# A second PSUM bank for the sums of heads, taken from the scores, with new orders of work

### What is the reference?

```python
scores = jnp.einsum('bhqd,bhkd->bhqk', q, k) / jnp.sqrt(HD)      # 16 graphs, 12 heads, 512 x 512
scores = scores + beta * adj_e
scores = jnp.where(adj_e > 0, scores, -9000000000000000.0)
probs = jax.nn.softmax(scores, axis=-1)
out = jnp.einsum('bhqk,bhkd->bhqd', probs, v)
```

```python
u = u_left * adj_tri + u_left * diag_mask + u_right * jnp.swapaxes(adj_tri, 1, 2)
delta_exp_u = jnp.exp(u) * adj
attention = delta_exp_u / (jnp.sum(delta_exp_u, axis=2, keepdims=True) + 1e-10)
ctx = jnp.matmul(attention, h_lin)
h = jax.nn.relu(_layer_norm(ctx, ln_a[l], ln_b[l]))
```

### Which lines change?

One PSUM bank moves from the scores to the sums. Scores have three banks in place of four, so the `qk` of a unit waits for the low half of the unit three before. The sums of heads alternate between two banks by group of four units, so the first `pv` of a group waits for the copy of the group before last. The order strings of all five engines are new in every kind of turn in which they mix streams; the operations, their shapes and their number stay as they were.

```diff
-SCORES = 4
+SCORES = 3
@@ ORDERS, TENSOR (the other engines' strings are replaced in the same way)
         'turn': (
-            "K2 F1 K1 F1 K1 G2 F2 G1 K1 F1 K1 G1 F1 G1 F1 K1 G1 F2 K1 G2 K1 F2 G1 K2 F1 K1 F1 G2 F1 K1 F1 K2 "
...
+            "F1 K4 G2 K1 F2 G1 F1 K1 G1 F1 G1 F1 G1 F1 K1 F1 G1 K1 G1 K1 F2 K1 G1 F1 K1 G1 F1 K1 F1 G1 K3 F1 "
...
         'last': (
-            "K2 G1 K1 F2 K1 G1 K1 F1 K1 F1 K1 F1 K1 F2 G1 F2 K3 F3 K3 F1 K1 F1 K2 F1 K1 F5 K3 F1 K3 F3 K2 F1 "
-            "K2 F5 K1 F2 K1 F1 K2 F1 K1 F1 K2 F1 K1 F2 K3 F2 K1 F2 K3 F3 K2 F3 K11"
+            "F1 K3 G1 K1 F2 K1 F2 K2 F2 K1 G1 F1 K1 F2 K3 F2 K1 F2 K2 F1 K2 F2 K2 F1 K1 F1 G1 F3 K1 F1 K2 F1 "
+            "K2 F3 K3 F1 K1 F2 K1 F1 K1 F1 K1 F1 K2 F1 K1 F3 K2 F1 K2 F1 K1 F2 K1 F1 K1 F1 K2 F1 K1 F1 K1 F1 "
+            "K2 F2 K8"
...
-        heads_out = bank("heads_out")
+        heads_out = [bank("heads_out0"), bank("heads_out1")]
...
                 if c == 0:
-                    need(pe, summed, s // GROUP)
+                    need(pe, summed, s // GROUP - 1)
...
-                    nc.tensor.matmul(heads_out[:, cols], pT[:, s % TURNED, j, :], v_sb[:, j, h, :],
+                    nc.tensor.matmul(heads_out[s // GROUP % 2][:, cols], pT[:, s % TURNED, j, :], v_sb[:, j, h, :],
                                      start=(j == 0), stop=False)
-                    last = nc.tensor.matmul(heads_out[:, high], pT[:, s % TURNED, NB + j, :], v_sb[:, j, h, HD:],
+                    last = nc.tensor.matmul(heads_out[s // GROUP % 2][:, high], pT[:, s % TURNED, NB + j, :], v_sb[:, j, h, HD:],
                                             start=False, stop=(j == NB - 1))
...
                 nc.scalar.copy(sums[:, r % 2, :, :].rearrange("p h c -> p (h c)"),
-                               heads_out[:, 0:GROUP * V_COLS]).then_inc(summed, 1)
+                               heads_out[r % 2][:, 0:GROUP * V_COLS]).then_inc(summed, 1)
```

More of the change, by code:

```diff
@@ L222 @@
         -1: (
-            "X1 H1 X2 A1 H2 A11 H1 A2 H1 A3 H1 A2 H1 A1 X1 A6 X1 A3 H2 X1"
+            "X1 H1 X2 A1 H2 A4 H1 A10 H1 A2 X1 H1 X1 A4 H1 A1 X1 H2 A7"
         ),
         0: (
-            "B5 P1 B16 A1 B1 P1 A2 B3 A2 B1 A7 B1 A1 B3 A1 B1 X1 B2 A4 Q2 A4 Q1 A3 Q1 A1 Q2 A3 X2"
+            "B12 P1 B10 A1 B1 A1 B2 A4 B1 A6 B3 P1 A3 B3 A1 B1 A1 Q1 A1 X2 Q1 A4 Q2 A3 X1 Q1 A1 Q1 A3"
         ),
         'turn': (
[5 rows of a table removed]
[6 rows of a table added]
         ),
         'drain': (
[5 rows of a table removed]
[5 rows of a table added]
         ),
         'last': (
[3 rows of a table removed]
[4 rows of a table added]
         ),
@@ L249 @@
         -1: (
-            "H1 A1 H2 A15 H1 A4 H1 A1 H1 A7 H3"
+            "H2 A1 H1 A9 H1 A10 H1 A1 H1 A7 H3"
         ),
         0: (
-            "B21 A1 B3 A1 B1 A2 B1 A2 B1 A2 B1 A3 B1 A2 B1 A2 B1 A4 B3 Q2 A6 Q4 A3"
+            "B24 A1 B1 A3 B1 A2 B1 A2 B1 A2 B1 A1 B1 A2 B1 A6 B3 Q1 A1 Q1 A4 Q1 A1 Q3 A3"
         ),
         'turn': (
[6 rows of a table removed]
[6 rows of a table added]
         ),
         'drain': (
[5 rows of a table removed]
[5 rows of a table added]
         ),
         'last': (
[4 rows of a table removed]
[4 rows of a table added]
         ),
@@ L278 @@
         -1: (
-            "X3 A1 J2 A2 J2 A8 X1 A1 X2"
+            "X3 A1 J1 A1 J1 A2 J2 A7 X2 A1 X1"
         ),
         0: (
-            "B1 P1 B2 P1 B8 P1 B2 A1 B2 J1 A1 B1 J1 A2 J1 B1 P1 A1 J1 A6 X1 V1 A1 V1 X2 V2"
+            "B4 P1 B1 J1 B6 P1 J1 P1 B2 A1 B3 J2 A3 B1 A7 V2 X1 A1 X1 V2 P1 X1"
         ),
         'turn': (
-            "P1 M1 P2 M1 N1 B1 P1 M1 B4 N1 B5 J1 B1 M3 J1 B4 A1 B2 A2 M1 J1 A2 M1 J1 A6 M1 X1 P1 M2 V1 A1 P1 "
-            "N1 V1 M1 P1 N1 V1 X1 V1 X1 P1"
+            "M1 P2 N1 P1 B1 P1 B4 M1 B1 N1 B5 M2 B1 J1 B2 M1 B2 A1 J2 B1 A2 M1 J1 M1 A2 M1 A3 X1 A2 V1 A1 M1 "
+            "P1 M1 P1 M1 A1 V1 N1 M1 P1 N1 V1 P1 V1 X2"
         ),
         'drain': (
-            "P1 M1 P1 N1 P2 M1 B1 N1 B3 M2 B7 M2 B1 M2 B4 P1 B1 M1 P1 M1 P1 M1 N1 M1 N1 V4 P1"
+            "P2 M1 B1 N1 P1 M1 P1 B2 N1 M1 B4 M1 B4 M3 B5 P1 M1 B1 M1 V1 M1 V1 M1 N1 V1 P1 M1 N1 P2 V1"
         ),
         'last': (
-            "M1 P1 N1 P2 M1 P1 N1 M9 N1 M1 N1 M1 N1 M1 N1"
+            "P2 M1 P2 N1 M2 N1 M8 N1 M1 N1 M1 N1 M1 N1"
         ),
@@ L296 @@
         -1: (
-            "X1 H1 X2 H3 J3 X1 J1 H1 X1 H4 X1 H1"
+            "X1 H1 X2 H4 J2 H1 J2 X1 H2 X2 H2"
         ),
         0: (
-            "X1 P1 R1 J4 P1 S1 X1 S1 X1 G1 P1 S1 G1 S1"
+            "P1 J1 R1 P1 X1 J2 X1 J1 X1 P1 S3 G2 S1"
         ),
         'turn': (
-            "X1 K3 P1 G1 K5 G1 K5 N1 K1 J1 K2 J1 K5 S1 K1 N1 S1 K1 X1 R1 G1 K3 J1 K2 G1 K2 J1 K6 P1 K3 P1 K2 "
-            "X1 S2 K1 G1 K1 P1 G1 K3 S2 N1 K1 N1 K1"
+            "P1 K2 G1 K1 G1 K6 X1 K5 N1 K2 J1 K1 J1 K1 S1 K2 N1 K2 S1 R1 K3 G1 K2 J2 K1 G1 K6 X1 K2 P1 K4 P1 "
+            "K1 S1 X1 K3 S1 K2 P1 G2 K1 S2 N2 K1"
         ),
         'drain': (
-            "K1 P1 K1 G1 K4 G1 K4 N1 K3 N1 K5 R1 K4 S2 K1 G1 K3 G1 K8 P1 K8 P1 K1 P1 S2 K1 G2 S1 N1 K2 S1 K2 "
-            "N1"
+            "K4 P1 K2 G2 K6 N1 K2 N1 K2 R1 K4 S1 K4 S1 G1 K2 G1 K8 P1 K5 P1 K5 S1 P1 S1 G1 K2 G1 S2 K2 N2"
         ),
         'last': (
-            "K3 G1 P1 K3 S1 K6 G1 K3 N1 K4 S1 K5 G1 K2 G1 K16 N1 K8 N4"
+            "K3 P1 K4 G1 K1 S1 G1 K9 G1 K1 S1 K8 G1 K24 N6"
         ),
```

### Where does the old version spend its time?

How to read it: one execution, slowest core, us unless ns; L and a number is a source line. 1 busy time by engine, 2 the same in 40 slices (tenths; PEclk the granted TensorE clock), 3 DMA queues, 4 the chain that set the end, 5 groups by cost and what they waited for, 6 DMA issues and landing times.

```text
span 1989.5 us, 49802 instructions
## 1 busy us (share of the span) xinstructions
PE 1875.7 (94%) x17472; PEld 1266.2 (64%) x17472; DVE 1748.0 (88%) x4174; ACT 1619.4 (81%) x3034; POOL 1277.1 (64%) x1691
## 2 busy tenths in 40 slices
PE   7799999999999999999999999999999999999764
PEld 4466666766666676666667666666766666676432
DVE  3447999999999998999999999999999999999887
ACT  4447797988979798897979889797988979888775
POOL 4463676767667676766767676676766667675442
PEclk9899999999999999999999999999999999999765
DMA  5207999999999999999999999999998999999899
GB/s 184 83 20 145 185 196 195 188 191 180 199 192 197 194 188 186 181 198 197 191 200 188 183 182 197 201 191 199 186 182 182 201 198 191 192 182 186 171 200 177
DMA packets 942873, 361.94 MB, mean 182 GB/s; under 512 B 823968, under 2 KB 917920, under 8 KB 942624
## 3 DMA queue, kind: packets, MB, share of 16 engines
q1 hardware_dynamic: 942624, 358.77, 90.9%
HBM read 119.54 MB, written 37.75 MB: 79 GB/s over the span
## 4 chain that ended last, share of the span: by engine, by line
PE 65%; DVE 14%; ACT 7%; issue 5%; DMA 5%; POOL 2%; SPq 0%; DVEq 0%; ACTq 0%; POOLq 0%
PE work L671 43%; PE scores L795 6%; DMA pT<-p_split 5%; PE work L742 4%; PE heads_out L809 4%; PE work L744 3%; PE work L743 3%; DVE scores L1120 3%; DVE p_split L1126 2%; PE heads_out L811 2%; ACT scores L929 1%; DVE xb_lo L1103 1%; ACT p_split L938 1%; DVE qk_split L1009 1%; DVE v_sb L1110 1%
## 5 line engine op out<-in xcount | busy, mean ns | idle before, releaser
L929 ACT ACTIVATE scores<-scores,neg_max 128x512 f32<-128x512 f32 x768 | 509.7, 673 | 83.9 <-DVE neg_max L1120 82.1
L1120 DVE CUSTOM_DVE_ANT_0 scores<-scores,bias 128x512 f32<-128x512 f32 x768 | 526.4, 694 | 35.3 <-PE scores L795 31.8
L1126 DVE SCALAR_TENSOR_TENSOR p_split<-scores,p_split 128x512 f16<-128x512 f32 x768 | 514.1, 680 | 44.1 <-ACT p_split L938 42.5
L938 ACT ACTIVATE p_split<-scores 128x512 f16<-128x512 f32 x768 | 450.3, 603 | 13.9 <-DMA pT<-p_split 5.9
L795 PE MATMUL scores<-k_stack,q_stack 96*128 96x512 f16 x768 | 281.9, 394 | 28.0 <-DVE p_split L1126 25.1
L809 PE MATMUL heads_out<-v_sb,pT 128*128 128x66 f16 x3072 | 266.7, 194 | 35.0 <-DMA pT<-p_split 23.2
L809 PEld LDWEIGHTS heads_out<-v_sb,pT 128*128 128x128 f16 x3072 | 222.8, 99 | 90.2 <-DMA pT<-p_split 27.1
L811 PE MATMUL heads_out<-v_sb,pT 128*128 128x34 f16 x3072 | 256.3, 181 | 0.0
L811 PEld LDWEIGHTS heads_out<-v_sb,pT 128*128 128x128 f16 x3072 | 204.7, 97 | 55.0 <-issue 5.5
L742 PE MATMUL work<-hl_hi,e_hi 128*128 128x386 f32 x512 | 193.6, 378 | 10.9 <-POOL e_lo L1248 10.9
L1286 POOL TENSOR_TENSOR heads<-sums 128x128 f32<-128x128 f32 x192 | 94.9, 494 | 136.4 <-ACT sums L944 134.0
(11 more groups left out here) (128 smaller groups left out, 5783.6 us busy)
## 6 DMA issues: line engine op xcount, KB each, us to landing
qk_dram<-qk_split SPq DMA_DIRECT2D x96, 256.0 KB, 3.0
q_stack<-qk_dram SPq DMA_DIRECT2D x144, 128.0 KB, 3.5
k_stack<-qk_dram SPq DMA_DIRECT2D x144, 128.0 KB, 3.0
adjT_sb<-in_adjT SPq DMA_DIRECT2D x64, 256.0 KB, 3.0
bias<-in_adj SPq DMA_DIRECT2D x64, 256.0 KB, 3.2
xT_stage<-in_xT SPq DMA_DIRECT2D x48, 256.0 KB, 3.2
rows<-in_x SPq DMA_DIRECT2D x16, 768.0 KB, 6.2
pT<-p_split SPq DMA_TRANSPOSE x768, 3.6
```

Source lines behind the costliest of these rows:

```text
L929: nc.scalar.activation(scores[s % SCORES][:, :], scores[s % SCORES][:, :], ACT.Exp, bias=neg_max[:, s % UNITS:s % UNITS + 1], scale=-1.0). ...
L938: nc.scalar.mul(p_split[:, s % SPLITS, 0, :], scores[s % SCORES][:, :], P_SCALE).then_inc(p_hi_done, 1)
L1120: nc.vector.tensor_tensor_reduce(out=scores[s % SCORES][:, :], in0=scores[s % SCORES][:, :], in1=bias[:, i, :], scale=-1.0 / SCORE_SCALE, ...
L1126: nc.vector.scalar_tensor_tensor(out=p_split[:, s % SPLITS, 1, :], in0=scores[s % SCORES][:, :], scalar=P_SCALE, in1=p_split[:, s % SPLITS ...
```

### How long did it take before?

| | before |
|---|---|
| median of three runs | 1991.02 us (1990.74 to 1994.17) |
| profiled execution | 1991.21 us, span 1989.5 us |
| TensorE matmul busy | 1875.7 us, 94% |
| VectorE busy | 1748.0 us, 88% |
| ScalarE busy | 1619.4 us, 81% |
| GpSimd busy | 1277.1 us, 64% |
| DMA, main queue | 90.9% of 16 engines |

### Did it help?

Slower: a run takes 0.51% more time than it did.

The changed kernel takes 2001.08 us (median of five runs, 1999.57 to 2004.58) against 1991.02 us: 0.51% slower, ratio 1.0051 with a 95% interval of 1.0039 to 1.0062. The profiled execution took 2001.99 us, its span is 2000.3 us.

A forecast was written before the change was run, and what follows sets the result against it. The prediction took TensorE to set the pace through the middle of the run. From 1991 us it took 4 us for the new orders and nil for the two bank changes together, giving 1987 us, range 1973 to 2004 us.

The forecast's parts named there:

- TensorE sets the pace in the turns: From 1000 to 1700 us TensorE is busy 689.60 of 700 us at full clock, VectorE 651.10 us.
- A unit holds its bank for 2.64 us, and that must more than double before TensorE stops: Scores banks: four passes hold one for 2.64 us; three banks allow 7.1 us between uses, four allow 9.4 us.
- TensorE waited 0.2 us for a scores bank, so the bound is not felt: Between 300 and 1830 us TensorE waited only 0.2 us for a free scores bank, so losing one is not felt there.
- After 1830 us the two banks are worth nothing together: Last scores: most of 9.4 us copy waits go, scores-bank waits of 24.9 us may grow 8 us; together nil.
- The new orders win 4 us of TensorE's idle time: From 300 to 1830 us, better orders can win at most about 23 us of TensorE's idle time; 4 us was credited.
- The way to the other side: With three banks, VectorE queueing reaches TensorE every turn, 1 us in each of 14, giving 2005 us; chance of slower 0.34.

### Why was the prediction wrong?

It forecast 1987 us, 4 us faster; the kernel became 10 us slower, 2001.08 us. The main cause that the runs show is the missing fourth scores bank: it had been in use, and under the new orders TensorE waits for one of the three that are left. A turn takes 116.92 us where it took 116.21 us, 8.5 us in the twelve middle turns. About half of the loss is this waiting. With VectorE's second pass replaced by one of nearly the same length that does not read the bank, the change cost 7.3 us in all (1997.16 against 1989.87 us), and its last product of the layers' context rows began 9.0 us later; with the bank given back one pass earlier as well, 4.3 of these 9.0 us returned, and the kernel took 1992.42 us. The other half stands at other waits of the new orders. That the orders had to be so because a bank was missing is argued from one run: moving the banks under nearly the old orders cost 671 us.

- **TensorE sets the pace in the turns: right.** It kept 98.8% busy at the full clock, and the loss shows as 6536 matmuls in 700 us in place of 6583.
- **A unit holds its bank for 2.64 us, and that must more than double before TensorE stops: this step failed.** The 2.64 us were four medians of pass lengths. A bank is held from the score matmul to the end of the low half, the queueing between the passes included, and that is 7.7 us on average in the kernel before (16.1 us at the longest). Three banks allow 7.1 us at a unit every 2.36 us, so the average unit already held its bank longer than that.
- **TensorE waited 0.2 us for a scores bank, so the bound is not felt: the reading failed.** No wait with four banks says nothing on three. In that same trace 250 of 528 score matmuls started before the bank of the unit three earlier was free. This could have been read ahead, by setting starts of score matmuls against ends of low halves.
- **After 1830 us the two banks are worth nothing together: right in sum.** TensorE's wait for a scores bank grew from 24.9 to 36.9 us, by 12 us where 8 were forecast, its wait for the copy of the sums fell from 9.4 to 3.8 us, and what follows the last context-row product took 142.8 us before and 142.4 us after.
- **The new orders win 4 us of TensorE's idle time: this failed in sign.** They cut TensorE's stalls (the time between the starts of two matmuls beyond the usual) before the products with the values from 0.90 to 0.06 us a turn and those before transposes from 1.50 to 1.06 us. They brought 0.83 us before score matmuls, 0.53 us of it right behind a bank's release and 0.3 us before the first score matmul of a graph, and 0.58 and 0.74 us more before layer products and context rows. Even with the waits for the bank taken away the last context-row product began 4.7 us later than in the kernel before with the same replaced pass (1852.4 against 1847.7 us). Idle time of the engine at the limit is an upper bound on what an order can win, and it was taken for a chance of winning.
- **The way to the other side, 1 us in each of 14 turns through waits for one of three banks, 2005 us: nearest to what came, and right in part.** The loss is 0.71 us a turn, and the waits for a bank are a third to a half of it; that the time came so near to 2005 us owes as much to the other stalls, which this step did not have. The 2.64 us gave no reason to rate it higher.

The second bank for sums was used: in 105 of 126 groups the first product with the values started before the copy of the group before had ended, which one bank forbids. There was little to win by it in the turns, where the kernel before waited for that copy once between 300 and 1830 us, for 0.8 us. Keeping one bank for sums under nearly the new orders cost 401 us. The new orders need that bank, then, as nearly as the old ones need the fourth for scores.

Left open: why the rest of the loss in the turns is there. The traces show where it stands, at the first score matmul of a graph (0.3 us a turn), before layer products (0.58 us) and before context rows (0.74 us), less what was won elsewhere, with longer waits for low halves of the layers' data. No run took these waits away, so that they are the cause of the other half is argued, not shown.

### What carries over to other kernels?

Whether a buffer can be spared is read from how many are held at once, from the first write to the last read with the queueing between, and not from the sum of the pass lengths or from the absence of waits for it. In a kernel with fixed orders on every engine, buffers and orders are one design: changing either alone cost 34% and 20% here, and the re-laid order hid most of the lost buffer but left a toll of 0.6% in every turn. When TensorE is the limit, compare counts of matmuls per stretch, since its busy time can rise while its work slows. When a buffer is given back earlier as a test, split the gain by stage: here 3.1 us of it came in a stage that had lost nothing.

### What did the runs show of the hardware?

VectorE's low half, with 512 columns of 32 bits and 512 of 16 bits as inputs, took 684 ns on average with one input in PSUM, and 891 ns with both in SBUF (653 ns at the least, 1801 ns at the longest), while GpSimd's multiplication by the adjacency in the middle of the run rose from 1285 to 1392 ns. With it the kernels of 1991 and 2001 us both took 2131 us, with VectorE as the busiest engine. The Trainium skill (SBUF — State Buffer, section Who interferes with whom) says that a VectorE instruction with two SBUF inputs contends with a GpSimd instruction that reads SBUF, because its second input comes through an interface that the two share. The trace agrees: with both inputs in SBUF, the 118 low halves between 400 and 1700 us that ran while GpSimd was idle took 681 ns on average (690 ns at the most), and the 173 that ran wholly beside a busy GpSimd took 1128 ns; in the changed kernel, with one input in PSUM, the same two groups took 683 and 688 ns. The statistics of 480 columns from one SBUF input, in the same place, took 656 ns at the median and 664 ns at the most.
